# Experts' second product by token with a three-part bias term, a different order of the set-up, and rope's sum and bfloat16 split on GpSimd

**Trace summary.** How to read it: one execution, slowest core, us unless ns; L and a number is a source line. 1 busy time by engine, 2 the same in 40 slices (tenths; PEclk the granted TensorE clock), 3 DMA queues, 4 the chain that set the end, 5 groups by cost and what they waited for, 6 DMA issues and landing times.

```text
span 664.1 us, 11132 instructions
## 1 busy us (share of the span) xinstructions
PE 572.2 (86%) x3750; PEld 298.1 (45%) x3750; DVE 450.4 (68%) x1773; ACT 370.4 (56%) x587; POOL 151.4 (23%) x288
## 2 busy tenths in 40 slices
PE   3386655879999889989899999997999989999997
PEld 2162111344445334544447545543465434545554
DVE  2669878447796689656897579974997749812320
ACT  3211533489447844587436973587536862497442
POOL 4000212244112320333102431223211430133100
PEclk9965675969999999999999999999999989999999
DMA  6540250003400530017000260016100350000000
GB/s 216 152 122 4 92 135 2 4 3 128 96 1 7 179 76 1 7 49 191 17 0 7 89 167 1 1 60 180 23 1 6 95 145 1 5 20 1 0 17 16
DMA packets 29815, 38.50 MB, mean 58 GB/s; under 512 B 3435, under 2 KB 25119, under 8 KB 29471
## 3 DMA queue, kind: packets, MB, share of 16 engines
q1 hardware_dynamic: 29758, 37.79, 20.1%
HBM read 22.66 MB, written 15.65 MB: 58 GB/s over the span
## 4 chain that ended last, share of the span: by engine, by line
PE 40%; DVE 32%; DMA 10%; ACT 10%; issue 5%; SPq 3%; POOL 0%; DVEq 0%; ACTq 0%; POOLq 0%
DVE junk L991 18%; PE accum_y L847 9%; PE work L727 7%; PE work L657 3%; PE score L822 3%; ACT pT L561 3%; PE work L670 3%; DMA ks<-k_stack_d 3%; PE score L833 2%; PE work L662 2%; PE work L672 2%; PE work L671 2%; DMA k_stack_d<-parts 2%; DVE rope_b L969 2%; PE work L679 2%
## 5 line engine op out<-in xcount | busy, mean ns | idle before, releaser
L991 DVE CUSTOM_DVE_ANT_0 junk<-score,mask_q 128x384 bf16<-128x384 f32 (+3 forms) x512 | 216.1, 486 | 32.3 <-PE score L822 31.3
L561 ACT ACTIVATE pT<-score 128x1024 f32<-128x1024 f32 x160 | 156.4, 1028 | 32.5 <-PE score L833 32.1
L474 POOL TENSOR_SCALAR_AFFINE_SELECT pT<-pT 128x256 f32<-128x256 f32 (+1 forms) x224 | 99.2, 461 | 214.8 <-ACT pT L561 212.1
L637 ACT ACTIVATE hid<-work,b 128x512 f32<-128x512 f32 x128 | 87.4, 687 | 95.4 <-PE work L672 94.7
L847 PE MATMUL accum_y<-hid,w 128*128 128x512 f32 x256 | 136.2, 616 | 0.0
L822 PE MATMUL score<-ks,qs 64*128 64x384 bf16 (+3 forms) x512 | 63.1, 328 | 31.0 <-DVE row_max L991 20.8
L670 PE MATMUL work<-xe,w 128*128 128x512 f32 x128 | 82.3, 643 | 4.1 <-DVE xe_low L1068 2.9
L727 PE MATMUL work<-pT,v 128*32 128x512 f32 (+3 forms) x1024 | 79.5, 453 | 0.0
L833 PE MATMUL score<-qs,ks 64*128 64x384 bf16 (+3 forms) x512 | 58.6, 317 | 11.9 <-ACT pT L561 6.5
L822 PEld LDWEIGHTS score<-ks,qs 64*128 64x128 bf16 x512 | 17.8, 96 | 85.3 <-DVE row_max L991 45.2
L847 PEld LDWEIGHTS accum_y<-hid,w 128*128 128x128 f32 x256 | 43.0, 190 | 21.7 <-issue 11.2
(11 more groups left out here) (148 smaller groups left out, 731.3 us busy)
## 6 DMA issues: line engine op xcount, KB each, us to landing
qs<-q_stack_d SPq DMA_DIRECT2D x32, 256.0 KB, 4.5
ks<-k_stack_d SPq DMA_DIRECT2D x32, 256.0 KB, 5.0
q_stack_d<-parts SPq DMA_DIRECT2D x8, 384.0 KB, 2.6
k_stack_d<-parts SPq DMA_DIRECT2D x8, 384.0 KB, 2.5
q_stack_d<-parts SPq DMA_DIRECT2D x8, 256.0 KB, 2.9
k_stack_d<-parts SPq DMA_DIRECT2D x8, 256.0 KB, 2.9
x_item<-in_x SPq DMA_DIRECT2D x4, 256.0 KB, 7.1
w<-in_W2T SPq DMA_DIRECT2D x1, 1024.0 KB
```

The costliest lines, as they stand in the source:

```text
L474: ins = pool.affine_select(out=tile, in_=tile, compare_op=ALU.is_ge, fill=0.0, base=0, pattern=[[0, tile.shape[1]], [1, P]], channel_multi ...
L561: nc.scalar.activation(dst, src, ACT.Exp, scale=SCALE).then_inc(sc_free[i].sem, 1)
L637: nc.scalar.activation(hid[:, c % 4, :], W[i][:, :], ACT.Relu, bias=b1[:, c:c + 1])\
L991: ins = V_.tensor_tensor_reduce(junk[:, i, spare:spare + cols], SC[i][:, j, to:to + cols], mask_q[:, T - cols:T], 1.0, -3e38, ALU.add, ALU ...
```

**Old kernel.**

- time, median of 3 runs: 667.6 us (666.52 to 669.24)
- profiled execution: 665.79 us, its span 664.1 us
- busy: TensorE / VectorE / ScalarE / GpSimd: 572.2 / 450.4 / 370.4 / 151.4 us
- chain that ended last, by engine: PE 40%, DVE 32%, DMA 10%, ACT 10%, issue 5%
- the experts' second product (L847, PE): 136.2 us in 256 halves of a float32 matmul of 512 columns, 616 ns each
- TensorE busy in 0 to 46 / 46 to 120 / 120 to 250 us: 23.4 of 46 / 45.5 of 74 / 114.9 of 130 us
- TensorE busy in 250 to 400 / 400 to 540 / 540 to 625 us: 141.6 of 150 / 129.6 of 140 / 83.1 of 85 us

**Computes.**

```python
def mla_attention(x, ...):                      # 16 heads of 8
    q = heads(x @ Wq.T); latent = layernorm(x @ Wdkv.T, ln_g, ln_b)
    k, v = heads(latent @ Wuk.T), heads(latent @ Wuv.T)
    q, k = apply_rope(q), apply_rope(k)
    attn = softmax(where(causal, q @ k.T / sqrt(8), -inf))
    return (attn @ v) @ Wo.T
def moe(x, ...):                                # 4 experts of 512 hidden units, the best one for each token
    onehot = one_hot(argmax(x @ gate_w.T + gate_b), 4)
    h = relu(einsum('btd,ehd->bteh', x, W1) + b1)
    y = einsum('bteh,edh->bted', h, W2) + b2
    return einsum('bted,bte->btd', y, onehot)
def ffn(x):
    x = x + mla_attention(rmsnorm(x, norm1_w), ...)
    return x + moe(rmsnorm(x, norm2_w), ...)
x = x + 0.5 * ffn(layernorm(x))
x = x + cosine_attention(layernorm(x))          # softmax of cosine similarities, plus its input
x = x + 0.5 * ffn(layernorm(x))
```

**Change tried.** Three things change, and the string that merges the streams is another one throughout.

- The experts' second product takes the hidden units as the stationary operand, four matmuls of 128 columns instead of one of 512, so that tokens come out on the partitions. The transposes of the result (T_Y) and ScalarE's copy ahead of them (yT) go; VectorE reads the bank directly. The idle experts' constant and b2 become one table per token class, split into three bfloat16 parts, that one bfloat16 matmul of 48 rows puts into the bank first (stream o); it replaces a float32 matmul of 4 rows. The one-hot is turned by one transpose instead of four.
- In the set-up, two passes of 16 matmuls over W2 become one of 16 matmuls of 48 x 128 and one more; the sine and cosine tables are loaded by ScalarE's queue; VectorE, not GpSimd, clears v; the bfloat16 parts are stored as each is ready, not after the third; the padding rows of k are loaded once; in the merged order the first item's T_Z comes ahead of split_q.
- From the second item on GpSimd does rope's sum and the split's two subtractions.

```diff
-        pe.matmul(bank[:, 0:1], w2[:, c, :], relu_b1[:, c:c + 1], start=(c == 0), stop=(c == NCH - 1))
-    for c in range(NCH):
-        last = pe.matmul(bank[0:NE, P:P + D], relu_b1_by_e[:, c, :], w2[:, c, :], ...)
+        pe.matmul(bank[0:NOWN, 0:D], idle_b1[:, c, :], w2[:, c, :], start=(c == 0), stop=False)
+    return pe.matmul(bank[0:NOWN, 0:D], in_rows..., b2[:, :], start=False, stop=True)
...
 def turn_onehot(bank):
-    for t in range(NT):
-        last = pe.transpose(bank[0:NE, :].bitcast(BF16)[:, t * P:(t + 1) * P], onehot[:, t, :], ident_b[:, :])
+    return pe.transpose(bank[0:NOWN, :].bitcast(BF16)[:, 0:P], onehot..., ident_b[:, :])
...
+def own_values(item):
+    pe.wait_ge(*y_free.at(item, 0))
+    pe.wait_ge(*read_out(item, "T_OH"))
+    if item == 0:
+        pe.wait_ge(own_ready, 1)
+    pe.matmul(accum_y[:, :], ohT[:, :], own[:, :, :].rearrange("r t d -> r (t d)"), start=True, stop=False)
+
 def second(item, c):
-    if c == NCH // 2:
-        pe.wait_ge(*read_out(item, "T_OH"))
-        pe.matmul(accum_y[:, :], own_bias[:, :], ohT[:, :], start=False, stop=False)
     pe.wait_ge(*read_out(item, f"HIDDEN{c}"))
-    pe.matmul(accum_y[:, :], w2[:, c, :], hid[:, c % 4, :], start=(c == 0), stop=(c == NCH - 1))
+    for t in range(NT):
+        last = pe.matmul(accum_y[:, t * P:(t + 1) * P], hid[:, c % 4, t * P:(t + 1) * P], w2[:, c, :],
+                         start=False, stop=(c == NCH - 1 and t == NT - 1))
...
-    elif what == "turn_y":
-        nc.scalar.activation(yT[:, :], accum_y[:, :], ACT.Identity, bias=idle_neg[:, 0:1]).then_inc(y_free.sem, 1)
...
 def finish(item):
-    dve.wait_ge(*filled(item, "T_Y"))
+    dve.wait_ge(*y_full.at(item, 1))
...
+def turned(item, name):                         # GpSimd
+    pool.wait_ge(*read_out(item, name))
+    pool.tensor_tensor(rope_a[:, :], rope_a[:, :], rope_b[:, :], ALU.add)
+def split(item, s):                             # GpSimd
+    pool.wait_ge(*cast_done[s].at(item, 1))
+    pool.tensor_tensor(rope_b[:, :], rope_a[:, :], parts[:, s, 0, :], ALU.subtract)
+    pool.wait_ge(*cast_done[s].at(item, 2))
+    pool.tensor_tensor(parts[:, s, 2, :], rope_b[:, :], parts[:, s, 1, :], ALU.subtract)
...
 def setup_experts():                            # VectorE
-    V_.tensor_scalar(relu_b1[:, :], b1[:, :], 0.0, None, ALU.max)
-    for e in range(NE):
-        last = V_.tensor_copy(relu_b1_by_e[:, e * NC:(e + 1) * NC, e:e + 1], ...)
+    V_.scalar_tensor_tensor(out=idle_b1[:, :, :], in0=b1..., scalar=0.0, in1=others[:, :, :], op0=ALU.max, op1=ALU.mult)
...
-    V_.tensor_scalar(idle_neg[:, :], W[bank][:, 0:1], -1.0, None, ALU.mult)
-    V_.tensor_tensor(own_bias[:, :], W[bank][0:NE, P:P + D], b2[:, :], ALU.add)
+    then(V_.tensor_copy(own_parts[0][:, :], W[bank][0:NOWN, 0:D]))
+    V_.tensor_tensor(own_rest[:, :], W[bank][0:NOWN, 0:D], own_parts[0][:, :], ALU.subtract)
+    then(V_.tensor_copy(own_parts[1][:, :], own_rest[:, :]))
+    V_.tensor_tensor(own_parts[2][:, :], own_rest[:, :], own_parts[1][:, :], ALU.subtract)
...
 def store_stack(item, s):
-    sp.wait_ge(*parts_ready[s].at(item, 1))
-    for first, n, part in SLOTS:
+    for first, n, part in reversed(SLOTS) if s == 0 else SLOTS:
+        last = part if s else n - 1
+        sp.wait_ge(*(parts_ready[s].at(item, 1) if last == 2 else cast_done[s].at(item, last + 1)))
```

More of the change, by code:

```diff
@@ L46 @@
 NCH = NE * NC
+NPART = 3
+NOWN = NT * NPART * NE
 NHALF = NPAIR // 2
@@ L111, in events_of @@
         names = CHAIN
+    elif stream == "o":
+        names = ["T_OH", ("own", 0)]
     else:
@@ L115, in events_of @@
             names += [f"HIDDEN{c}", ("second", c - 1)]
-        names += [("second", NCH - 1), "turn_y", "T_Y"]
+        names += [("second", NCH - 1), "finish"]
     return [(*x, item) if isinstance(x, tuple) else ("work", x, item) if x[0].isupper() else (x, 0, item) for x in names]
-STREAMS = "fmspce"
+STREAMS = "fmspoce"
 MERGE = """
[L123 to L131, removed]
+ff0ffffffffsf1fmmfmmmmfmfmmmmffmmmfffmmmssmmssmmssmsssmmsmmmpfmspsspsspmssspsmpsmmmpmmmpsmmccfmmmmfm
+mmccfmfcoffssccsssssofsspssfffppsspscesseesspmmeeesscpemmeemeemmpmmpemeeccmceefmmeeemmfefmceffmmsffe
+mmmecefmccfeeeeoeeesseesssccosseesspsseeeeefffsspeeemspsscffepmmeeefsspssfcepemmpmmpfeffffcfmmffcffe
+ceeeeecffmmcceeemmoeeefcefeeeffmmsfcmoffeemmffeeeemmceeeeeeefemmfeeeffmmefmemsssffssscsfmspmsffssffp
+mffspsmpssfssfsspsfmpmmppmmcecfemmeemefmmcsfemfmfeecfmmcffeeecceeefoeesscoeeesseefssceeffsspmeffmsfs
+sfepsmfsmffmmfeesspssffffpemmpsscpfsmfpfmeepmmcecsefmmeefmmecefmfmfeeemmcfeeemmcfeeeocceceffsseeosse
+feesseessespssfcpemmpsseefmsffemmepessfffsspsscffffffpemmfpmmeepmmcfccffeeemmceefmemmfecfsmfmeeemmoe
+eemffmecccefeeffoeesseesseesseesesspssepsscemsesmemmpsmemspsmesscemmpmmppmmeepmmcemcsmmeeecemmeceemc
+meeeccoeeeeecosseesseesseesseesspsscpeesspsseepsspssceeeppepeceeceeeeceececceeceoeeceoeeeeeeeeeceeee
 ceeeeeeeeeeeeeeeeeee
@@ L189, in program @@
         b2 = sb("b2", [NE, D])
[L190 to L193, removed]
+        in_rows = sb("in_rows", [NE, NT * NPART, NE])
+        own_rest = sb("own_rest", [NOWN, D])
+        own_parts = [sb(f"own_parts{k}", [NOWN, D], BF16) for k in range(NPART)]
+        own_at = sb("own_at", [NOWN, NT, NPART])
+        own_sum = [sb(f"own_sum{k}", [NOWN, NT, D]) for k in range(2)]
+        own = sb("own", [NOWN, NT, D], BF16)
         n1w = sb("n1w", [P, 1])
@@ L266, in program @@
         accum_y = ctx.enter_context(nc.psum_tensor("accum_y", [P, 512], F32))
+        others, idle_b1 = [pT[:, 0, j, 0:NCH * NOWN].rearrange("p (c o) -> p c o", o=NOWN) for j in range(2)]
         w1_raw, w1_high = [part[:, :, :].rearrange("p e n -> p (e n)") for part in (hid, esim)]
@@ L315, in program @@
         setup_steps = sem("setup_steps")
+        own_steps = sem("own_steps")
+        own_split = sem("own_split")
+        own_ready = sem("own_ready")
         block = ctx.enter_context(nc.Block())
@@ L363, in _ @@
                 sp.dma_start(dst, src).then_inc(late_loads, 16)
+            for i in range(2):
+                for j in range(2):
+                    sp.dma_start(ks[i][64 * j + MAXROW:64 * j + 64, :, :],
+                                 w["pad_k"].rearrange("s (d j p) n -> j (s d) p n", d=HD, j=2)[j]).then_inc(padded, 16)
             for item in range(1, B):
@@ L369, in store_stack @@
                 stack = (q_stack_d, k_stack_d)[s]
-                sp.wait_ge(*parts_ready[s].at(item, 1))
-                if item:
-                    for half in range(2):
-                        sp.wait_ge(*stack_loaded[s][half].at(item, 0))
-                for first, n, part in SLOTS:
-                    src = parts[:, 1, 0:n, :] if s else parts[:, 0, part:part + 1, :].to_broadcast([P, n, T])
+                for first, n, part in reversed(SLOTS) if s == 0 else SLOTS:
+                    last = part if s else n - 1
+                    sp.wait_ge(*(parts_ready[s].at(item, 1) if last == 2 else cast_done[s].at(item, last + 1)))
+                    if item and last == 0:
+                        for half in range(2):
+                            sp.wait_ge(*stack_loaded[s][half].at(item, 0))
+                    src = parts[:, 1, part:part + 1, :].to_broadcast([P, n, T]) if s else parts[:, 0, 0:n, :]
                     sp.dma_start(stack[first:first + n].rearrange("s m n -> m s n"), src)\
@@ L390, in load_stack @@
                 for j in range(2):
-                    sp.dma_start(dst[64 * j:64 * j + 64, NHALF * half:NHALF * (half + 1), :], rows_of(src, j, half))\
+                    rows = (64, MAXROW)[s]
+                    sp.dma_start(dst[64 * j:64 * j + rows, NHALF * half:NHALF * (half + 1), :], rows_of(src, j, half))\
                       .then_inc(stack_loaded[s][half].sem, 16)
@@ L409, in store_result @@
                 dst = between if item < B else out
-                sp.wait_ge(*read_out(item, "T_Y"))
+                sp.wait_ge(*y_free.at(item, 1))
                 sp.dma_start(dst[item % B].rearrange("(t p) d -> p t d", p=P), res[:, :, :])\
                   .then_inc(out_stored.sem, 16)
-            sp.wait_ge(padded, 32)
+            sp.wait_ge(padded, 16 * 5)
             for what, k, item in SCHEDULE:
@@ L449, in _ @@
             pool.memset(zn[:, :, LAT:LAT + 1], 1.0)
-            pool.memset(v[:, :, :, HD:HD + 1], 1.0)
+            for e in range(NE):
+                pool.memset(others[:, e * NC:(e + 1) * NC, :].rearrange("p c (g e) -> p c g e", e=NE)[:, :, :, e:e + 1], 0.0)
             for m in (ident, ident_b):
@@ L456, in _, with place_own @@
                                pattern=[[-1, P]], channel_multiplier=1).then_inc(setup_pool, 1)
+            pool.affine_select(out=own_at[:, :, :], in_=own_at[:, :, :], compare_op=ALU.is_ge, fill=0.0, base=0,
+                               pattern=[[-NPART * NE, NT], [-NE, NPART]], channel_multiplier=1).then_inc(own_steps, 1)
+            pool.wait_ge(own_steps, 1)
```

(87 more changed lines are left out.)

59 lines of the change are left out of this document (31 added, 28 removed).

**Outcome.** New time over old: 1.0128, so slower.

The kernel became slower: 676.75 us, median of 4 runs (673.22 to 678.4), against 667.58 us (666.52 to 669.24), ratio 1.0128 (95% interval 1.008 to 1.0176). The profiled execution took 673.22 us, its span is 671.5 us.

What follows compares the result with a forecast made beforehand. TensorE was taken to set the pace from 250 us on, set-up and VectorE's row maxima before; gains of 5.5 + 10 + 1.5 + 4 = 21 us were to bring 667.6 to about 647 us, range 636 to 660 us.

Steps and rivals of the forecast that it cites:

- Set-up, by-token product and end: Wins forecast at the first maxima (5.5 us), in TensorE's work per item (10 us in all) and in the last chain (1.5 us).
- GpSimd's share: From the second item, VectorE sheds 42 operations (31 us) to GpSimd, which keeps up; counted as 4 us won.
- The strongest other side: Experts' second product: weight loads wait for the relu, half unhidden, losing 45 us or more, about 690 us; slower 0.07.

**Why the prediction was wrong.**

**The step that failed.** 647 us (636 to 660) was forecast, 676.75 us came. The forecast summed operations: what each engine gets rid of and what it gets. The string that merges the six streams was replaced too, and the sum has no term for it; it was taken as neutral, and TensorE was taken to stay busy from 250 us on as before (354 of 375 us up to 625 us; it came to 342 us in the changed kernel). That is the step that failed, and the main cause of the outcome: with the old order put back and everything else of the change kept, the kernel takes 658.2 us, ratio 0.9858 (0.9808 to 0.9909), with the new order 676.75 us. The order costs 18.5 us. Instructions and engines are the same in both.

**Set-up, by-token product and end: right as a sum.** The forecast had 5.5 us at the start (one-column matmuls gone from the path to the first maxima), 1.3 us of TensorE an item, 10 us in all (a bfloat16 table product for a float32 one, and no transposes at the end of an item), and 1.5 us at the end, 17 us together. With the old order and the split left on VectorE, these parts alone bring the kernel to 646.48 us, ratio 0.9675 (0.9622 to 0.9728): 22.4 us won. In that kernel the first maximum comes at 41.5 instead of 46.0 us, 4.5 us won, and the last chain is 1.4 us shorter. The rest is 16.5 us (22.4 - 4.5 - 1.4), or 2.1 us an item, by the medians, but 12.4 us, or 1.5 us an item, by the two profiled executions, whose spans differ by 18.3 us (664.1 and 645.8). So the 1.3 us an item forecast is about right or somewhat low; no run divides the rest further. That these parts alone land on the forecast's 647 us is partly chance: its sum also held 4 us for GpSimd.

**GpSimd's share: wrong in sign with the old order.** Taking rope's sum and the split's subtractions from VectorE was forecast to win 4 us, on the grounds that GpSimd keeps up and that the 1.6 us longer chain to the stacks is mostly hidden. In the old order it costs 11.7 us (658.2 against 646.5 us). GpSimd does keep up as an engine (busy 203 of 656 us). But each split is a chain between it and ScalarE, cast, subtract, cast, and a subtract takes 1.2 us on GpSimd and 0.69 us on VectorE. ScalarE works in order, so what stands behind the second cast, exponentials among it, waits too: in one such place it is 3.04 us from the first cast to the exponentials behind the second, against 2.41 us. The exponentials fall behind, by 1.3 us at the first item and 10.0 us at the last, and GpSimd has 6% of the chain that ended last, against 1%. VectorE's relief is smaller than the 31 us forecast, 24.8 us (453.1 to 428.3), since its other operations take some 5 us longer beside GpSimd's. No run separates the two effects. In the new order, where VectorE's maxima are stretched, the same move wins 8.5 us; the maxima of items 3 to 6 then take 219.5 instead of 225.4 us. The Trainium skill ("Perfetto Trace Analysis", section "Optimizing Scalar/DVE Operations") warns that moving work between VectorE and GpSimd might not help, as the two share a read port to SBUF. The runs agree for the old order, by 11.7 us, and not for the new one.

**The strongest other side did not occur.** Eight weight loads of 0.19 us a chunk, hidden badly, were to bring 690 us. In the last item, where nothing else runs, a chunk takes 1.59 us instead of 1.55, over 128 chunks about 5 us, and the gain above already holds that. The kernel came out slower for another reason than the one that was named as the likeliest.

**Two slips in the forecast's sums, neither of which made it wrong.** TensorE idles for 44 us from 46 to 250 us before (204 less 45.5 and 114.9), not 51. Half of eight loads of 0.19 us over 128 chunks is 97 us, not 45.

**How the order costs.** In the new order more other work stands between the row maxima of an item: items 3 to 6 need 219.5 us for their maxima, against 153.6 with the old order and GpSimd. Counted by the relus, 40 of the experts' chunks fall in these stretches instead of 29, with 16 instead of 5 in item 3's; item 4's hold fewer (5 instead of 11), but all of item 3's late exponentials. Then, between an item's last maximum and its first exponential, TensorE has gaps: over the three such seams of items 4 to 6 it is idle for 15.9 of 49.4 us at a granted clock of 0.80 to 0.93, against 0.6 of 29.0 us at 1.00 with the old order. Beyond 160 us TensorE is busy 9.1 us longer, at a mean clock of 0.97 instead of 1.00, and idle 6.6 us longer: together the 15.7 us by which the spans differ. The loss comes in two places. Compared with the old order, the last maximum is 28.6 us late at item 3, only 6.9 and 6.7 us at items 4 and 5, where item 1's experts are already done (28.7 us earlier), and 17.2 and 16.2 us at items 6 and 7.

**What stays open.** Which displacement in the order costs most isn't settled. That the next item's split of k blocks ScalarE in the seam was tried: moved to behind the sixth score event of the item before, it shortens the seams of items 5 and 6 by 7.5 and 3.6 us and the kernel takes 678.4 us, no gain; the maxima of items 5, 6 and 7 then start 5.7, 7.0 and 4.8 us later. Joining the new order's first part to the old one's rest, or the reverse, gave 665.9 to 685.3 us, all slower than the old order throughout, and the amounts don't add up. What the runs show is that the order as a whole costs 18.5 us; that stretched maxima, TensorE's idle time and the lower clock are the way in which it does is read from the traces, and no run isolated it.

**What to carry to other kernels.**

Where streams are merged by hand on engines that work in order, the order is a change of its own: time it apart from the change of operations, since it can swallow a gain that is real (here 22.4 us), and judge it by what the busiest engine still has to do while another phase starts, not by any one wait. An operation moved to an idle engine that needs 1.2 instead of 0.7 us can hold up a third engine that stands between two of its steps, however idle the new engine is. Shortening one visible wait proves little until the total moves: here two waits shrank by 7.5 and 3.6 us, the next maxima started 7.0 and 4.8 us later, and the total did not fall.

**What the runs showed of the hardware.**

A VectorE subtraction with both inputs in SBUF took 1.53 us instead of 0.69 us while GpSimd ran a subtraction. Timeline, after, and then the line's operations (shortest, median and longest in ns) before and after:

```profile
442.27 1.57 POOL L528 TENSOR_TENSOR parts<-rope_b,parts 128x512 bf16<-128x512 f32 x1 [0.74 <-ACT parts L630]
...
442.86 1.53 DVE L1122 TENSOR_TENSOR n2T_low<-n2T,n2T_high 128x512 f32<-128x512 f32 x1
```

```profile
L1060 DVE TENSOR_TENSOR n2T_low<-n2T,n2T_high x8: 691/692/776, 152.6 to 629.1; 128x512 f32<-128x512 f32 x8
```

```profile
L1122 DVE TENSOR_TENSOR n2T_low<-n2T,n2T_high x8: 691/1528/1643, 134.9 to 638.9; 128x512 f32<-128x512 f32 x8
```

The Trainium skill ("SBUF — State Buffer", section "Who interferes with whom") says that a VectorE instruction with two SBUF inputs contends with a GpSimd instruction that reads SBUF. The trace agrees: 1.53 against 0.69 us.

Eight float32 weight loads a chunk instead of two in the second product cost almost nothing in the last item: each takes 0.19 us, and a chunk grew by 0.04 us, from 1.55 to 1.59 us.
